# RWKV-style scan block: outputs by 32-column tiles, values copied over partitions by DMA, key products on POOL

**Profile.** The page is one execution under the profiler, slowest core; times in us unless marked ns, Lnnn a source line. Parts: engine busy times, 40 slices in busy tenths (PEclk is TensorE's granted clock), DMA queues, the critical chain, the costliest instruction groups (busy, mean ns, idle before and its releaser), DMA issues.

```text
span 1345.0 us, 18208 instructions
## 1 busy us (share of the span) xinstructions
PE 1145.7 (85%) x4848; PEld 648.0 (48%) x4848; DVE 978.8 (73%) x2366; ACT 708.3 (53%) x1087; POOL 615.8 (46%) x869
## 2 busy tenths in 40 slices
PE   3576778999898989989799979999898998989896
PEld 1244545555545545555455545455454555555432
DVE  2477888879696968879497877969587887958311
ACT  1544446466564636466464545656355655634454
POOL 0145555555455545555355544545455554545100
PEclk9888879999999989999899999999899999989998
DMA  2000000000000000000000000000000000000000
GB/s 112 0 9 17 1 16 1 4 14 8 16 1 25 1 25 0 8 16 8 16 0 24 0 24 0 8 16 0 24 0 24 0 16 0 17 1 17 0 9 16
DMA packets 7442, 16.61 MB, mean 12 GB/s; under 512 B 956, under 2 KB 956, under 8 KB 7240
## 3 DMA queue, kind: packets, MB, share of 16 engines
q1 hardware_dynamic: 7368, 15.84, 3.4%
HBM read 11.65 MB, written 4.19 MB: 12 GB/s over the span
## 4 chain that ended last, share of the span: by engine, by line
PE 40%; DVE 36%; issue 18%; ACT 4%; DMA 1%; DVEq 1%; SPq 0%; POOL 0%; ACTq 0%; POOLq 0%
DVE state L898 7%; DVE upd L894 6%; PE sa_ps L360 6%; PE o_ps L353 5%; PE fin_a L541 5%; PE pre_a L311 3%; PE pre_b L311 3%; DVE s_a L884 3%; PE fin_b L541 3%; PE vb_ps L311 3%; PE mid_ps L311 3%; PE mid_ps L495 2%; DVE kv L872 2%; DVE y L1046 2%; PE fin_a L311 1%
## 5 line engine op out<-in xcount | busy, mean ns | idle before, releaser
L1094 POOL TENSOR_TENSOR plus_kv<-state,kv 128x128 f32<-128x128 f32 x512 | 285.4, 557 | 578.5 <-DVE state L898 542.2
L360 PEld LDWEIGHTS sa_ps<-s_a,con 128*128 128x128 f32 x1024 | 174.6, 196 | 387.6 <-DVE s_a L884 332.8
L360 PE MATMUL sa_ps<-s_a,con 128*128 128x128 f32 x1024 | 233.0, 311 | 122.1 <-DVE s_a L884 114.9
L894 DVE TENSOR_TENSOR upd<-sa_ps,b_t 128x128 f32<-128x128 f32 x512 | 144.8, 283 | 179.9 <-PE sa_ps L360 179.2
L1087 POOL TENSOR_TENSOR s_r<-state,r_t 128x256 f32<-128x256 f32 x256 | 218.6, 854 | 1.0 <-DVE state L898 1.0
L898 DVE TENSOR_TENSOR state<-upd,plus_kv 128x128 f32<-128x128 f32 x512 | 153.7, 300 | 17.6
L884 DVE TENSOR_TENSOR s_a<-state,a_t 128x128 f32<-128x128 f32 x512 | 149.3, 292 | 17.7
L353 PE MATMUL o_ps<-s_r,con 128*128 128x128 f32 x1024 | 142.4, 285 | 1.5 <-POOL s_r L1087 1.5
L541 PE MATMUL fin_b<-h_e,mat 128*128 128x512 f32 x256 | 129.6, 604 | 7.6 <-ACT pick L776 6.8
L353 PEld LDWEIGHTS o_ps<-s_r,con 128*128 128x128 f32 x1024 | 131.7, 201 | 1.7 <-POOL s_r L1087 1.7
L541 PE MATMUL fin_a<-h_e,mat 128*128 128x512 f32 x256 | 122.1, 593 | 0.0
(11 more groups left out here) (185 smaller groups left out, 2021.0 us busy)
## 6 DMA issues: line engine op xcount, KB each, us to landing
x_in<-xT SPq DMA_DIRECT2D x16, 256.0 KB, 2.7
x_res<-xT SPq DMA_DIRECT2D x16, 256.0 KB, 2.8
outT<-res SPq DMA_DIRECT2D x16, 256.0 KB, 2.0
mat<-mats SPq DMA_DIRECT2D x1, 2306.0 KB
con<-consts SPq DMA_DIRECT2D x1, 840.0 KB, 4.3
hid<-b SPq DMA_DIRECT2D x3, 8.0 KB
vec<-vecs SPq DMA_DIRECT2D x1, 11.5 KB, 4.5
```

Source lines behind the costliest of these rows:

```text
L360: mm(sa_ps[:, 0:STATE], k("sum8"), s_a[:], start=True, stop=True).then_inc(s["sa"], 1)
L894: tt(ib(upd[:]), ib(sa_ps[:, 0:STATE]), over_i(b_t[c.slot][:, t * B:(t + 1) * B]), ALU.mult).then_inc(s["upd"], 1)
L1094: tt(plus_kv[:, (t % 2) * STATE:(t % 2 + 1) * STATE], st(t), kv[:, at:at + STATE], ALU.add).then_inc(s["plus_kv"], 1)
```

**Starting point.**

| what | value |
|---|---|
| time, median of 3 runs | 1345.38 us (1345.16 to 1351.12) |
| the profiled execution: span | 1345.0 us |
| PE busy | 1145.7 us (85%) |
| DVE busy | 978.8 us (73%) |
| ACT busy | 708.3 us (53%) |
| POOL busy | 615.8 us (46%) |
| from 110 to 1150 us: PE, DVE, ACT, POOL busy | 918.28, 827.02, 570.42, 531.34 us of 1040 |
| granted TensorE clock in that stretch | 0.97 |
| POOL, means of one from 600 to 900 us: plus_kv, r_t | 560 ns, 1669 ns |
| chain of waits, by engine | PE 40%, DVE 36%, issue 18%, ACT 4% |

**Reference program.**

```python
def step(state, inp):
    r_t, d_t, k_t, v_t, a_t, b_t = inp
    sa = jnp.einsum('bhij,bhj->bhi', state, a_t)
    state = state * d_t[:, :, None, :] + sa[..., None] * b_t[:, :, None, :] + v_t[..., None] * k_t[:, :, None, :]
    return (state, jnp.einsum('bhij,bhj->bhi', state, r_t))
...
o = _gn_heads(o.reshape(Bx, Tx, C), gn_w, gn_b)
o = o + ((rh * kh * r_k).sum(-1, keepdims=True) * vh).reshape(Bx, Tx, C)
x = x + o * g @ W_o
xf = _ln(x, ln_ffn_w, ln_ffn_b)
kf = xf + (_shift(xf) - xf) * ffn_x_k
x = x + jnp.square(jax.nn.relu(kf @ W_ffn1)) @ W_ffn2
```

**Patch.** The heads' values are stored in another order of channels (value index i first, then head), by permuting W_v, g2, W_o, gn_w and gn_b and the group sums. W_v is centred for the scan (each head's mean over i is taken off the values once, in `val_scan`), so the outputs need no mean taken off. The values go from `val_c` (16 partitions for each i) to `val_rep` (128 partitions) by eight DMAs for each quarter, issued by SyncE. The products kv are made by POOL from `val_rep` and the keys, 256 columns each, four a quarter, one in every second step. The outputs of a quarter are 8 matmuls with 128 x 32 matrices into the four 32-partition groups of o_ps, all in one step. ScalarE's repeating, TensorE's transposes and VectorE's kv products are gone.

```diff
@@ SyncE @@
+            def replicate(c, q):
+                slot, turn = q % 2, q // 2
+                free = c.count(4 * (q - 2) + 4, 4 * QUARTERS)
+                if not isinstance(free, int) or free > 0:
+                    sp.wait_ge(s["kv"], settled(sp, free))
+                if q == 0:
+                    sp.wait_ge(s["val_c"], settled(sp, c.count()))
+                for i in range(N):
+                    heads = val_c[i * H:(i + 1) * H, q * QCOLS:(q + 1) * QCOLS].unsqueeze(1).broadcast_to([H, N, QCOLS])
+                    sp.dma_start(val_rep[slot][:, i * QCOLS:(i + 1) * QCOLS], heads).then_inc(s[f"val_rep{slot}"], 16)
+            def pre(c):
+                yield 17
+                replicate(c, 0)
+                yield 18
+                replicate(c, 1)
+            def scan(c):
+                yield 1
+                replicate(c, 2)
+                yield 8
+                replicate(c, 3)
...
@@ TensorE @@
                 pe.wait_ge(s["wo_sb"], 4)
+                nc.tensor.transpose(fin_b[:, 0:C], w("W_v"), k("ident")).then_inc(s["wv_turned"], 1)
+                pe.wait_ge(s["wv_sb"], 1)
+                mm(fin_b[:, C:2 * C], val_scan[:], k("center8"), start=True, stop=True,
+                   skip_group_check=True).then_inc(s["wv_c"], 1)
+                pe.wait_ge(s["wv_sb"], 2)
...
-            def spread(c, q, half):
...
-                for n in range(N // 2):
-                    last = nc.tensor.transpose(vb_ps[:, n * QCOLS:(n + 1) * QCOLS],
-                                               val_rep[half][:, n * C:(n + 1) * C], k("ident"))
-                last.then_inc(s["vb"], 1)
-            def outputs(c, q, half):
...
-                for n in range(N // 2):
-                    i = half * N // 2 + n
-                    last = mm(o_ps[:, q * QCOLS:(q + 1) * QCOLS], k("gather", i), part[:, i],
-                              start=(i == 0), stop=(i == N - 1), skip_group_check=True)
+            def outputs(c, q):
...
+                for odd in range(2):
+                    for pair in range(N // 2):
+                        i = 2 * pair + odd
+                        last = mm(o_ps[32 * pair:32 * pair + 32, q * QCOLS:(q + 1) * QCOLS], k("gather", i, 32),
+                                  part[:, i], start=(odd == 0), stop=(odd == 1), skip_group_check=True)
+                last.then_inc(s["o"], 1)
...
-                if at in (3, 4) and done[0].has():
-                    outputs(*done, at - 3)
+                if at == 3 and done[0].has():
+                    outputs(*done)
...
-                for n in range(QUARTERS):
-                    last = mm(pre_a[:, n * C:(n + 1) * C], mix["v"][:, n * QCOLS:(n + 1) * QCOLS], w("W_v"),
-                              start=(n == 0), stop=True, skip_group_check=True)
-                last.then_inc(s["v"], 1)
+                one(pre_a[:], val_scan[:], mix["v"][:], "v")
...
-                for n in range(QUARTERS):
-                    last = nc.tensor.transpose(pre_a[:, n * QCOLS:(n + 1) * QCOLS],
-                                               val_tm[c.slot][:, n * C:(n + 1) * C], k("ident"))
-                last.then_inc(s["vt"], 1)
+                pe.wait_ge(s["val_c"], c.count())
+                one(pre_a[:], w("W_v"), mix["v"][:], "val_mm")
...
@@ ScalarE @@
-            def replicate(c, q, half):
...
-                f(to, heads, ACT.Identity).then_inc(s["val_rep"], 1)
...
@@ VectorE @@
-            def spread_kv(c, q, half):
...
@@ POOL @@
+            def spread_kv(c, q, part):
+                if part == 0:
+                    pool.wait_ge(s["k_t"], c.count())
+                if part in (0, 2):
+                    pool.wait_ge(s[f"val_rep{q % 2}"], c.count(16 * N * (q // 2 + 1), 32 * N))
+                to = kv[:, (q % 2) * QUARTER * STATE:(q % 2 + 1) * QUARTER * STATE]
+                to = to.rearrange("p (t i b) -> p i t b", t=QUARTER, i=N)[:, part * 2:part * 2 + 2]
+                values = val_rep[q % 2][:, part * 2 * QCOLS:(part + 1) * 2 * QCOLS]
+                values = values.rearrange("p (i t b) -> p i t b", i=2, t=QUARTER)
+                keys = k_t[c.slot][:, q * QCOLS:(q + 1) * QCOLS].rearrange("p (t b) -> p t b", t=QUARTER)
+                tt(to, values, keys.unsqueeze(1).broadcast_to([128, 2, QUARTER, B]), ALU.mult).then_inc(s["kv"], 1)
...
             def scan_step(c, t, stages):
...
                 tt(plus_kv[:, (t % 2) * STATE:(t % 2 + 1) * STATE], st(t), kv[:, at:at + STATE],
                    ALU.add).then_inc(s["plus_kv"], 1)
+                q, at = divmod(t, QUARTER)
+                nxt = (c, q + 1) if q + 1 < QUARTERS else (c + 1, 0)
+                if at % 2 == 1 and nxt[0].has():
+                    spread_kv(*nxt, at // 2)
```

More of the change, by code:

```diff
@@ L63 @@
 _at = 0
-for _name, _w in [("center", C), ("mean", C), ("mean8", C), ("sum8", C), ("ident", C),
-                  ("gather", N * C), ("rank", 4 * E)]:
+for _name, _w in [("center", C), ("mean", C), ("mean8", C), ("center8", C), ("sum8", C), ("sum8v", C), ("ident", C),
+                  ("gather", N * 32), ("rank", 4 * E)]:
     K[_name] = _at
@@ L157, in build @@
         val, gate, bonus = sb("val", COLS), ring("gate", COLS), ring("bonus", COLS)
-        val_rep = [sb(f"val_rep{n}", N // 2 * C) for n in range(2)]
-        val_tm = ring("val_tm", COLS)
+        val_rep = [sb(f"val_rep{n}", N * QCOLS) for n in range(2)]
+        val_scan = sb("val_scan", C)
+        val_c = sb("val_c", COLS)
         xf, x2x = single("xf", B + COLS), single("x2x", COLS)
@@ L194, in build @@
         res = single("res", COLS)
-        sa_ps, o_ps, vb_ps = bank("sa_ps"), bank("o_ps"), bank("vb_ps")
+        sa_ps, o_ps, var_ps = bank("sa_ps"), bank("o_ps"), bank("var_ps")
         pre_a, pre_b, mid_ps, fin_a, fin_b = (bank(n) for n in ("pre_a", "pre_b", "mid_ps", "fin_a", "fin_b"))
@@ L201, in build @@
         names = """x_in x_res stored consts_in w_in consts_ready
-            wo_turned wo_sb wo_c bo_c c0 sq0 j0 ln0 rs0 xh0 x1 x1_keep c1 sq1 j1 ln1 rs1 xh1 xn carry dx mix_w mix_a mix_k mix_v mix_r mix_g
-            w1 th_w a1 low_a k key v val_tm val_rep vt val r rec g1 th_g w2 th_d a2 th_a dec cum p inv_p
+            wo_turned wo_sb wo_c wv_turned wv_sb wv_c bo_c c0 sq0 j0 ln0 rs0 xh0 x1 x1_keep c1 sq1 j1 ln1 rs1 xh1 xn carry dx mix_w mix_a mix_k mix_v mix_r mix_g
+            w1 th_w a1 low_a k key v val_c val_rep0 val_rep1 val_mm val r rec g1 th_g w2 th_d a2 th_a dec cum p inv_p
             sqk kks nrm lnk rk kk kki b_t a_t ka_f k2 k_t r_t rkb rkb_ps bonus bonus_b g2 gate
-            state s_a sa plus_kv upd vb kv s_r o
+            state s_a sa plus_kv upd kv s_r o
             o_sb gsq gj gln grs gxh gaff gg wo x2 x2x fc fsq fj fln frs fxh xf fcarry fdx kf
@@ L301, in finish @@
                 sp.wait_ge(s["stored"], 16 * CHUNKS)
-            pipeline(nc.sync, fill, [(2, norm), (-1, mid), (-3, last_norm)], None, finish)
+            pipeline(nc.sync, fill, [(2, norm), (1, pre), (0, scan), (-1, mid), (-3, last_norm)], None, finish)
         @block.tensor
@@ L329, in fill @@
                 pe.wait_ge(s["wo_sb"], 4)
-            def spread(c, q, half):
[L333 to L337, removed]
-                for n in range(N // 2):
-                    last = nc.tensor.transpose(vb_ps[:, n * QCOLS:(n + 1) * QCOLS],
-                                               val_rep[half][:, n * C:(n + 1) * C], k("ident"))
-                last.then_inc(s["vb"], 1)
-            def outputs(c, q, half):
[L345 to L348, removed]
+                nc.tensor.transpose(fin_b[:, 0:C], w("W_v"), k("ident")).then_inc(s["wv_turned"], 1)
[4 more added lines that the diff above has]
+            def outputs(c, q):
+                pe.wait_ge(s["s_r"], c.count(4 * q + 4, 4 * QUARTERS))
+                if q == 0 and c.has(1):
+                    pe.wait_ge(s["o_sb"], (c + -1).count())
                 part = s_r[:, (q % 2) * QUARTER * STATE:(q % 2 + 1) * QUARTER * STATE]
                 part = part.rearrange("p (t i b) -> p i t b", t=QUARTER, i=N)
-                for n in range(N // 2):
-                    i = half * N // 2 + n
-                    last = mm(o_ps[:, q * QCOLS:(q + 1) * QCOLS], k("gather", i), part[:, i],
-                              start=(i == 0), stop=(i == N - 1), skip_group_check=True)
-                if half:
-                    last.then_inc(s["o"], 1)
+                for odd in range(2):
[4 more added lines that the diff above has]
+                last.then_inc(s["o"], 1)
             def scan_step(c, t, stages):
@@ L444, in pre @@
                 pe.wait_ge(s["rec"], c.count())
-                one(pre_a[:], k("sum8"), rkb[:], "rkb_ps")
+                one(pre_a[:], k("sum8v"), rkb[:], "rkb_ps")
                 yield 24
@@ L449, in mid @@
                 if isinstance(c.base, int) and c.off == CHUNKS - 1:
-                    outputs(c, QUARTERS - 1, 0)
-                    outputs(c, QUARTERS - 1, 1)
```

(72 more changed lines are left out.)

2 lines of the change are left out of this document (removed).

**Effect.** Faster: a run takes 1.7% less time than it did.

The changed kernel takes 1324.99 us (median of 4 runs, 1321.67 to 1326.1) against 1345.27 us for the kernel before (median of 4 runs, one more than in the table ahead): ratio 0.9834, 95% interval [0.9811, 0.9857], so 1.7% faster. The forecast was 1295 us, 3.7% faster. The direction came out, the size did not: less than half of the forecast gain is there.

What follows compares the result with a forecast made beforehand. The scan's 512 steps, each as long as the fuller of VectorE and TensorE, were taken to bound the kernel: 1345 - 76 (VectorE) - 25 (TensorE) + 45 (POOL against VectorE) + 6 (fill) = 1295 us, range 1245 to 1335.

Steps and rivals of the forecast that it cites:

- The scan sets the time, and a step lasts as long as the fuller of VectorE and TensorE: Scan: its 512 steps set the kernel's time, each as long as the fuller engine, neither with much room.
- Four 32-column tiles run abreast: Output products on TensorE: four narrow tiles overlap, 60 to 70 us less work out of 142.4 us.
- the 25 us for TensorE's relief: Span: most of TensorE's relief falls in the same steps as VectorE's; the rest saves only 25 us.
- VectorE is relieved of 683 ns in seven steps a chunk, 4.8 us: Scan steps: seven of eight kv products sit unhidden beside another long VectorE operation; removing them saves 76 us over 16 chunks.
- POOL and VectorE slow each other, 45 us: Scan: eight VectorE operations a chunk meet a POOL product, 0.35 us each, adding 45 us over 16 chunks.
- A fill longer by 6 us: Start of the kernel: turning W_v and the first copies add some 6 us.
- The copies hide: Copies of the values: issued many steps ahead, they should hide; no time was added beyond the first ones.
- Every chunk was counted as a full one: Whole scan: VectorE's 76 us saved and POOL's 45 us lost were both reckoned as equal amounts in 16 chunks.
- POOL has the room: POOL: 256 products of 854 ns, 219 us, fit; a 3.1 us odd step is made up before plus_kv is due.
- The strongest way to a slower kernel: Odd steps: POOL falls behind, or products stretch VectorE by 154 us against 101 saved, about 1404 us; slower given 0.09.

**Why the prediction got the direction and missed the size.**

The main cause of the measured 20 us: what the change takes off VectorE and TensorE is largely given back, by POOL's new products in every chunk and by a slower start. With each of these products cut from 256 to 16 columns and all else kept, the kernel took 1286.33 us, 39 us less than the 1324.99 us of the full change. In the medians over ten chunks in the middle, the steps that held VectorE's key products gave 3.9 us a chunk and two steps that waited for TensorE behind the output products 1.35 us; six other steps lost 2.6 us, and with the short products these six took what they had taken before or less, but for 0.1 us in one. The first three chunks, in which the pipeline isn't full, took 9.7 us more than before.

The gain hangs on the narrow output tiles: with the products made 128 wide again, all eight in one step, and all the rest of the change kept, the kernel took 1346.88 us, ratio 0.9992 [0.9971, 1.0013] to the kernel before. The kernel before had them in two steps, four in each, so this run doesn't show what narrow tiles are worth against it. By steps that is the 1.35 us a chunk, by my estimate 16 x 1.35 = 22 us if every chunk were a full one.

Point by point:

- **The scan sets the time, and a step lasts as long as the fuller of VectorE and TensorE: right in the main.** Each later chunk fell from 74.67 to 72.15 us in the sum of its median steps. But the two also wait for each other in turn: VectorE sat idle for 182 us ahead of upd until the sa matmul ended, and TensorE for 183 us ahead of sa until s_a ended. The shortest steps after the change, such as step 5 of a chunk, still take 1.52 us, with VectorE idle for 0.58 us of it.
- **Four 32-column tiles run abreast: right, and the 25 us for TensorE's relief came near.** The output products took 142.4 us busy before and 43.9 after, 98.5 less where 60 to 70 us less were forecast; TensorE's busy time as a whole fell by 85 us where about 150 were forecast, transposes included. The two steps that got shorter by it give 1.35 us a chunk, 22 us over 16 full ones. The Trainium skill, "TensorEngine Tiling (Array Packing)", Key Properties, says that different tiles can load weights and multiply in parallel; this trace agrees.
- **VectorE is relieved of 683 ns in seven steps a chunk, 4.8 us: the first step that failed.** They gave 3.9 us, 62 us over 16 full chunks where the forecast had 76. Six of the seven steps gave 0.43 to 0.52 us. Step 26 of a chunk shows why: the product kv took its place in VectorE's queue for 0.60 us, start to start. It read PSUM and so ran while POOL's plus_kv did. Without it the next VectorE operation, b_t, meets plus_kv itself (944 ns); before, it met POOL's s_r (1028 ns), which is 0.08 us saved, and state is then held for 0.21 us by POOL's s_r: 0.60 + 0.08 - 0.21 = 0.47, measured 0.48. The seventh, step 11, gave 1.02 us, and step 12 took 0.95 of it back, since POOL's product with the gate came behind the new product, 1.71 us after the step's s_a instead of 0.57, and held the next s_a there instead of mix_w. In all a chunk gained 5.2 us in its steps, against 101 / 16 = 6.3 forecast for both engines.
- **POOL and VectorE slow each other, 45 us: the sum was about right, by luck, and the place was wrong.** Measured are 2.64 us a chunk, 42 us over 16. The forecast had eight VectorE operations a chunk meet a new product, at the price of a long one. But nearly all of the added VectorE time fell on the short operations of the chain, state and s_a, which went from 300 to 371 ns and from 292 to 336 ns, 58.9 us together; all other VectorE operations grew by 2.3. And most of that time lies under operations that POOL had before. All 61 of them that took over 0.6 us end 0.13 to 0.16 us after the POOL instruction they started in. That it is a wait and not shared bandwidth was shown by moving one operand of state to PSUM: all 512 took 291 to 293 ns, with POOL's work as before, and the kernel took 1299.4 us, 26 us less than the full change. The Trainium skill, "SBUF — State Buffer", Who interferes with whom, says that a VectorE instruction with two SBUF inputs contends with a GpSimd instruction that reads SBUF, that it is an exclusive lock, and that one with at most one SBUF input does not contend, outside the 2-port perf modes; the traces agree with each, with state at up to 1377 ns with both inputs in SBUF and 291 to 293 ns with one.
- **A fill longer by 6 us: not so, and it left out the clock.** The first scan step began at 65.5 us, 1.7 us earlier than before (67.2), and took 2.05 us longer; the second chunk's scan starts at 132.4 us, 131.4 before. But TensorE has less to do at the start, where the pipeline isn't full: from 130 to 150 us the granted clock is 0.50 after and 0.95 before, and the third chunk's scan starts 6.5 us late, at 203.6 us. With a 256-column filler matmul in each step of the first two chunks the clock of that stretch was 0.95, the third chunk's scan began at 197.1 us, as in the kernel before, and the kernel took 1318.54 us. The Trainium skill, "TensorE: Matmul & The Clock Gate", What's actually happening, calls the throttled clock the default, released by activity; the filler run agrees.
- **The copies hide: right.** Without them the kernel took 1323.31 us, ratio 0.9823 [0.9795, 0.985] against 0.9834 with them.
- **Every chunk was counted as a full one: the other step that failed.** The forecast took 16 chunks at (101 - 45) / 16 = 3.5 us each, less 6 us of fill, 50 us. By the traces the third chunk's scan begins 6.5 us late, the third chunk takes 3.2 us longer than before, the next twelve gain 26.5 us together, 2.2 each, and the last one with the draining 5.5: together 22.3 us between the two profiled executions. So the first three chunks cost 10 us where the forecast had them gain, and the inner ones brought 2.2 instead of 3.5. Of the 10 us the run with filler matmuls gives back 6.5; the rest of the slow start stays open.
- **POOL has the room: right as far as plus_kv goes** (POOL's sum of state and kv, for which VectorE waited 1.3 us in all), though the new products took 966 ns each and 247 us together, for 854 ns and 219 us forecast. And yet not the question: what is late at POOL isn't waited for, it stands in VectorE's way. Above their usual 0.29 us each, state and s_a took 63.3 us, and only 7.9 of these lie under the new products themselves; most of the rest lies under POOL's side operations, which the products push back over the chain: five kinds of them began 0.57 to 0.62 us after the step's s_a before and 1.71 to 2.18 us after it now. The strongest way to a slower kernel that the prediction named, products stretching VectorE for 154 us, had such a delay at about four times its price.

Left open: what the move of the key products and the missing transposes are worth each, and what wide output products would cost if split over two steps beside the rest of the change. The products put back on VectorE with everything else kept gave 1399.78 us, but that isn't the old arrangement: read out of SBUF beside POOL's work each takes 943 ns, out of PSUM 683.

**What to carry to other kernels.**

POOL isn't a free place for element-wise work while VectorE runs a chain of operations with both operands in SBUF: each long POOL instruction can hold that chain until it ends, so look for each whether the chain's next operation can start inside it, and give the short operations of the chain one PSUM operand first (here 26 us for one changed operand). An operation that reads PSUM can be hidden beside POOL, so moving it away frees less than its length. Where matmuls use few output rows, column tiles can relieve TensorE (here 142.4 to 43.9 us busy for the same products), but see whether TensorE still has enough work to keep its clock.

**What was not expected of the hardware.**

- state held by POOL for up to 1377 ns instead of 291, and the same operation with one operand in PSUM never held: 291 to 293 ns for all 512.
- Adding 64 fp32 matmuls of 256 columns (128 instructions) made the kernel 6.5 us faster, with a granted clock of 0.95 instead of 0.50 from 130 to 150 us and 0.94 instead of 0.52 from 190 to 210.
- A two-operand product of 512 columns takes VectorE 683 ns with one operand in PSUM and 943 ns with both in SBUF, next to a busy POOL; the one of 128 that met no POOL instruction took 679 ns.
